# Latent attention: two rough products at once on half the rows, an earlier first norm, and three banks in the routing

**Profile.** How to read it: one execution, slowest core, us unless ns; L and a number is a source line. 1 busy time by engine, 2 the same in 40 slices (tenths; PEclk the granted TensorE clock), 3 DMA queues, 4 the chain that set the end, 5 groups by cost and what they waited for, 6 DMA issues and landing times. The chain is left out here.

```text
span 877.7 us, 14697 instructions
## 1 busy us (share of the span) xinstructions
PE 768.0 (88%) x4856; PEld 501.4 (57%) x4856; DVE 596.5 (68%) x1371; ACT 431.3 (49%) x774; POOL 435.2 (50%) x450
## 2 busy tenths in 40 slices
PE   4889999985998888958999999999999999885786
PEld 3445555554897568924554556565655556333676
DVE  3488888674665946727567878878877776525673
ACT  1434445413435553312475757575757666543653
POOL 2545444303242433520194949576666758573443
PEclk9899999996899998965699999999999999986899
DMA  6400000002000000000000000000000000000012
GB/s 204 121 6 1 1 0 1 2 1 54 1 1 16 1 5 9 2 27 0 1 1 1 1 1 1 1 0 1 0 0 3 1 1 1 1 1 1 1 37 60
DMA packets 18660, 12.52 MB, mean 14 GB/s; under 512 B 4434, under 2 KB 17473, under 8 KB 18474
## 3 DMA queue, kind: packets, MB, share of 16 engines
q1 hardware_dynamic: 18218, 11.65, 4.5%
q0 software_dynamic: 384, 0.13, 0.1%
HBM read 9.53 MB, written 2.11 MB: 13 GB/s over the span
## 5 line engine op out<-in xcount | busy, mean ns | idle before, releaser
L1911 DVE TENSOR_REDUCE a_top<-a_ps_m 128x1 f32<-128x512 f32 x256 | 166.8, 665 | 63.0 <-PE a_ps_m L1690 62.4
L1829 ACT ACTIVATE a_expo<-a_ps_s 128x512 f32<-128x512 f32 x256 | 149.7, 603 | 77.9 <-PE a_ps_s L1700 71.9
L1641 POOL TENSOR_TENSOR a_expo_sum<-a_expo_sum,a_expo 128x512 f32<-128x512 f32 x112 | 146.9, 1312 | 17.8 <-ACT a_expo L1829 6.3
L1690 PE MATMUL a_ps_m<-a_key_hi,a_q_hi 128*128 128x512 f32 x256 | 112.1, 445 | 10.7 <-DVE a_top L1911 7.9
L1699 PE MATMUL a_ps_s<-a_q_both,a_key_hi 128*128 128x512 f32 x256 | 112.6, 440 | 1.1 <-ACT a_expo L1829 0.6
L1641 POOL TENSOR_TENSOR a_expo_sum<-a_expo 128x512 f32<-128x512 f32 x56 | 71.9, 1284 | 72.1 <-ACT a_expo L1829 72.0
L1700 PE MATMUL a_ps_s<-a_q_hi,a_key_lo 128*128 128x512 f32 x256 | 103.1, 403 | 0.0
L791 DVE TENSOR_TENSOR masked<-ps_e,causal 128x512 f32<-128x512 f32 x128 | 79.1, 679 | 11.6 <-PE ps_e L560 11.6
L1880 DVE RECIPROCAL a_inverse<-a_total 128x64 f32<-128x64 f32 x128 | 66.3, 531 | 25.0 <-ACT a_total L1818 25.0
L1699 PEld LDWEIGHTS a_ps_s<-a_q_both,a_key_hi 128*128 128x128 f32 x256 | 49.3, 193 | 56.1 <-ACT a_expo L1829 39.9
L1690 PEld LDWEIGHTS a_ps_m<-a_key_hi,a_q_hi 128*128 128x128 f32 x256 | 51.6, 202 | 43.8 <-DVE a_top L1911 24.5
(11 more groups left out here) (334 smaller groups left out, 1589.9 us busy)
## 6 DMA issues: line engine op xcount, KB each, us to landing
x<-in_L_attn_x_dram SPq DMA_DIRECT2D x8, 256.0 KB, 2.9
gates<-gate_scratch SPq DMA_DIRECT2D x1, 2048.0 KB, 7.2
out_dram<-x SPq DMA_DIRECT2D x8, 256.0 KB, 2.3
wmod<-in_L_wmod_dram SPq DMA_DIRECT2D x2, 384.0 KB, 3.5
f_wo<-in_L_attn_W_O_dram SPq DMA_DIRECT2D x1, 512.0 KB
z_w<-in_L_ffn_w_dram SPq DMA_DIRECT2D x2, 256.0 KB
cos<-in_cos_dram SPq DMA_DIRECT2D x1, 256.0 KB
sin<-in_sin_dram SPq DMA_DIRECT2D x1, 256.0 KB
```

What stands on the lines that cost most here:

```text
L1641: eng.tensor_tensor(expo_sum[:, h % RING, :], expo[:, h % RING, 0, :] if t == 1 else expo_sum[:, h % RING, :], expo[:, h % RING, t, :], AL ...
L1690: eng.matmul(ps_m[n % 2][:, :], q_hi[:, p, h, t * P:(t + 1) * P], key_hi[:, p, :], start=True, stop=True).then_inc(rough, 1)
L1829: eng.activation(expo[:, h % RING, t, :], ps_s[n % 2][:, :], ACT.Exp, scale=SCALE).then_inc(expo_done, 1)
L1911: eng.tensor_reduce(top[:, n:n + 1], ps_m[n % 2][:, :], AX.X, ALU.max).then_inc(top_done, 1)
```

**Timings so far.**

| what | value |
|---|---|
| median of 3 runs | 877.46 us (876.09 to 879.47) |
| profiled execution, its span | 879.92 us, 877.7 us |
| busy over the span: TensorE, VectorE, ScalarE, GpSimd | 768.0, 596.5, 431.3, 435.2 us |
| 480 to 520 us, inside the rounds: the same four | 38.85, 33.38, 26.66, 30.47 us of 40 |
| granted clock 400 to 440 us (the first round's end among it) | 0.58 |
| granted clock 480 to 520 us | 1.00 |
| exact scores of tile 0 of heads 1, 2 and 3 in one round start at | 528.89, 532.43, 535.99 us |

**Computes.**

```python
# block 1, attention; 8 heads
c_q, c_kv = h_t @ W_DQ + b_DQ, h_t @ W_DKV + b_DKV
q = concat(c_q @ W_UQ + b_UQ, c_q @ W_QR + b_QR)           # per head
k = concat(c_kv @ W_UK + b_UK, h_t @ W_KR + b_KR)
p = softmax(q @ k.T / sqrt(128 + 32))                      # per head
out = (p @ (c_kv @ W_UV + b_UV)) @ W_O + b_O               # x = x + gate * out

# block 0, routing: softmax and top 4 of 8 experts, capacity by a cumulative sum
g = einsum('th,eih->tei', x, dyn_gate_w)
u = einsum('th,eih->tei', x, dyn_up_w)
y = einsum('tei,ehi->teh', silu(g) * u, dyn_down_w)
# before every part
(x - mean(x)) / sqrt(var(x) + 1e-5) * scale + shift
```

**Modification.**

- Rough products: each contracts over 64 rows instead of 128, tile t on rows 0 to 63 and tile t + 1 on rows 64 to 127, issued together at even t. A pair waits until both banks are reduced. In the round without a `back`, the two banks of the exact scores are used as well, four in turn. The product is half as large as before, and the factor of the shift goes from -0.5 to -1.0.
- First norm: statistics, rstd and normalisation of sample 0 move from the linear attention into the preparing block, and the load of x goes ahead of that of the modulation weights. The small gate-weight product moves between the projections of sample 0.
- Routing: three banks each for gate and up, VectorE multiplies 7 of 32 units and GpSimd 25 (with ScalarE copying the up half for each), the exponentials come earlier among the units, and the clearing of old semaphores moves behind GpSimd's last product.

```diff
+        def rough_bank(n, alone):
+            return (ps_m + ps_s)[n % 4] if alone else ps_m[n % 2]
...
-                def rough_scores(s, p, h, t):
+                def rough_pair(s, p, h, t, alone):
...
-                    eng.wait_ge(top_done, s * HT + max(n - 1, 0))
-                    eng.matmul(ps_m[n % 2][:, :], q_hi[:, p, h, t * P:(t + 1) * P], key_hi[:, p, :],
-                               start=True, stop=True).then_inc(rough, 1)
+                    eng.wait_ge(top_done, s * HT + (max(n - 2, 0) if alone else n))
+                    for half in range(2):
+                        rows = slice(half * DKV, (half + 1) * DKV)
+                        at = slice((t + half) * P, (t + half + 1) * P)
+                        eng.matmul(rough_bank(n + half, alone)[:, :], q_hi[rows, p, h, at], key_hi[rows, p, :],
+                                   start=True, stop=True).then_inc(rough, 1)
...
-                            if front is not None:
-                                rough_scores(front, p, h, t)
+                            if front is not None and t % 2 == 0:
+                                rough_pair(front, p, h, t, back is None)
...
-                                eng.tensor_reduce(top[:, n:n + 1], ps_m[n % 2][:, :], AX.X, ALU.max).then_inc(top_done, 1)
+                                eng.tensor_reduce(top[:, n:n + 1], rough_bank(n, back is None)[:, :], AX.X, ALU.max).then_inc(top_done, 1)
...
-                        eng.tensor_scalar(shift[:, :], ps_f[TOP % 2][0:HT, 0:P], -0.5, None, ALU.mult).then_inc(emptied[TOP % 2], 1)
+                        eng.tensor_scalar(shift[:, :], ps_f[TOP % 2][0:HT, 0:P], -1.0, None, ALU.mult).then_inc(emptied[TOP % 2], 1)
```

The first norm, in the preparing block (sync, GpSimd, VectorE):

```diff
+                w.load_x(eng, a, k, 0)
                 for l in range(2):
                     eng.dma_start(wmod[:, l, :], a[f"L{l}_wmod"]).then_inc(wmod_in, 16)
-                w.load_x(eng, a, k, 0)
...
-                eng.memset(w.minus_half[:, :], -0.5)
+                eng.memset(w.minus_half[:, :], -0.5).then_inc(half_ready, 1)
+                eng.wait_ge(half_ready, 1)
+                w.norm_rstd(eng, k, 0)
...
+                w.norm_stats(eng, k, 0)
                 eng.wait_ge(rows_done, 1)
...
                                          ALU.add, ALU.mult).then_inc(rows_ready, 1)
+                w.normalise(eng, k, 0)
```

The routing:

```diff
-FIRST_EXP, COUNTING, PREFIX, SECOND_EXP = 6, 21, 22, 28
+FIRST_EXP, COUNTING, PREFIX, SECOND_EXP = 4, 21, 22, 25
+BY_VECTOR = (9, 16, 22, 24, 26, 28, 30)
+BY_POOL = tuple(n for n in range(B * DYN_UNITS) if n not in BY_VECTOR)
...
-        ps_g, ps_u = ([m.ps(f"r_ps_dyn_{n}{i}") for i in (0, 1)] for n in "gu")
+        ps_g, ps_u = ([m.ps(f"r_ps_dyn_{n}{i}") for i in range(3)] for n in "gu")
...
-                    if n == 2 * DYN_UNITS:
-                        k.sweep(eng)
                     eng.wait_ge(silu_done, n + 1)
-                    eng.wait_ge(up_copied, n // 2 + 1)
...
+                    eng.wait_ge(up_copied, i + 1)
+                    eng.tensor_tensor(r.product(s, u), silu_g[:, n % 4, :], up_kept[:, i % 3, :], ALU.mult).then_inc(product_done, 1)
+                k.sweep(eng)
```

More of the change, by code:

```diff
@@ L89, in __init__ @@
         self.w_in, self.x_in = m.sem("w_in"), m.sem("x_in")
+        self.stats, self.moments = m.sb("stats", [P, T, 6]), m.sb("moments", [P, T, 2])
+        self.var_eps, self.rstd = m.sb("var_eps", [P, T]), m.sb("rstd", [P, T])
+        self.xn = m.sb("xn", [P, T, D])
+        self.stats_done, self.moments_done, self.ve_done, self.rstd_done, self.xn_done = (
+            m.sem(n) for n in ("stats_done", "moments_done", "ve_done", "rstd_done", "xn_done"))
         self.W_IN = 13 * 16
@@ L98, in load, with norm_stats, norm_rstd, normalise @@
             eng.dma_start(dst[:, :], a[name].rearrange("(d o) -> d o", o=1)).then_inc(self.w_in, 16)
+    def norm_stats(self, eng, k, s):
+        eng.wait_ge(self.x_in, s * 16 + 16)
+        layer_norm_stats(eng, lambda t: k.x[:, s, t, :], self.stats, self.moments, self.stats_done, self.moments_done, k.passed, s)
+    def norm_rstd(self, eng, k, s):
+        eng.wait_ge(self.moments_done, s + 1)
+        apart(eng, k.passed)
+        eng.tensor_scalar(self.var_eps[:, :], self.moments[:, :, 1], EPS, None, ALU.add).then_inc(self.ve_done, 1)
+        eng.wait_ge(self.ve_done, s + 1)
+        eng.tensor_tensor(self.rstd[:, :], self.var_eps[:, :], self.minus_half[:, :], ALU.pow).then_inc(self.rstd_done, 1)
+    def normalise(self, eng, k, s):
+        eng.wait_ge(self.rstd_done, s + 1)
+        for t in range(T):
+            last = eng.tensor_scalar(self.xn[:, t, :], k.x[:, s, t, :], self.moments[:, t, 0:1], self.rstd[:, t:t + 1],
+                                     ALU.subtract, ALU.mult)
+        last.then_inc(self.xn_done, 1)
     def load_x(self, eng, a, k, s):
@@ L121, in prepare @@
         step, rows_ready = m.sem("gate_step"), m.sem("rows_ready")
-        rows_stored = m.sem("rows_stored")
+        rows_stored, half_ready = m.sem("rows_stored"), m.sem("half_ready")
         with nc.Block() as block:
@@ L389, in linear_attention @@
         wg1T, wg = m.sb("wg1T", [8, P]), m.sb("wg", [P, D])
-        stats, moments = m.sb("stats", [P, T, 6]), m.sb("moments", [P, T, 2])
-        var_eps, rstd = m.sb("var_eps", [P, T]), m.sb("rstd", [P, T])
-        xn, hT = m.sb("xn", [P, T, D]), m.sb("hT", [P, N])
+        xn, hT = w.xn, m.sb("hT", [P, N])
         act = {n: m.sb("act_" + n, [P, N]) for n in ("q", "q_rot", "k", "k_rot")}
@@ L412, in linear_attention @@
         wg_t, wg_c, wg_m, w_ready = S("wg_t"), S("wg_c"), S("wg_m"), S("w_ready")
-        stats_done, moments_done, ve_done, rstd_done = S("stats_done"), S("moments_done"), S("ve_done"), S("rstd_done")
-        xn_done, turned, hT_done, k_tok_done = S("xn_done"), S("turned"), S("hT_done"), S("k_tok_done")
+        turned, hT_done, k_tok_done = S("turned"), S("hT_done"), S("k_tok_done")
         filled, emptied = [S("filled0"), S("filled1")], [S("emptied0"), S("emptied1")]
@@ L445, in _ @@
                 eng.wait_ge(w_in, W_IN)
[L447 to L452, removed]
                 def turn_by_position(s, i):
@@ L489, in step @@
                     if ahead is not None:
-                        norm_rstd(ahead)
+                        w.norm_rstd(eng, k, ahead)
                     if front is not None:
@@ L496, in late @@
                     late_rstd(s)
-                norm_rstd(0)
                 turn_by_position(0, 0)
@@ L502, in _ @@
                 raw.pool_setup(eng)
-                norm_rstd(1)
+                w.norm_rstd(eng, k, 1)
                 k.sweep(eng)
@@ L509, in _ @@
             def _(eng):
[L510 to L515, removed]
                 def turn(s, late):
-                    eng.wait_ge(xn_done, s + 1)
+                    eng.wait_ge(w.xn_done, s + 1)
                     if late is not None:
@@ L655, in _ @@
                 turn(0, None)
-                for n in (Q, Q_ROT, K, K_ROT, V, GATE):
-                    project(0, n)
+                eng.wait_ge(w_in, W_IN)
+                project(0, Q)
+                eng.wait_ge(w_ready, 1)
+                project(0, Q_ROT)
+                eng.transpose(ps_e[0][0:8, 0:P], wg1[:, :], k.ident[:, :]).then_inc(wg_t, 1)
+                project(0, K)
+                project(0, K_ROT)
+                eng.wait_ge(wg_c, 1)
+                eng.matmul(ps_e[1][:, 0:D], wg1T[:, :], wg2[:, :], start=True, stop=True).then_inc(wg_m, 1)
+                project(0, V)
+                eng.wait_ge(w_ready, 2)
+                project(0, GATE)
                 turn_k(0, 0)
@@ L663, in _ @@
             def _(eng):
[L664 to L667, removed]
                 def modulate(s):
@@ L742, in _ @@
                 modulate(0)
-                for n in (Q, Q_ROT, K, K_ROT):
-                    bend(0, n)
+                bend(0, Q)
+                bend(0, Q_ROT)
+                eng.wait_ge(wg_t, 1)
+                eng.activation(wg1T[:, :], ps_e[0][0:8, 0:P], ACT.Copy).then_inc(wg_c, 1)
+                bend(0, K)
+                bend(0, K_ROT)
+                eng.wait_ge(wg_m, 1)
+                eng.wait_ge(w_ready, 1)
+                eng.activation(wg[:, :], ps_e[1][:, 0:D], ACT.Copy).then_inc(w_ready, 1)
                 keep_values(0, 0)
@@ L759, in _ @@
                 last.then_inc(w_ready, 1)
-                def norm_stats(s):
-                    eng.wait_ge(x_in, s * 16 + 16)
-                    layer_norm_stats(eng, lambda t: k.x[:, s, t, :], stats, moments, stats_done, moments_done, k.passed, s)
                 def normalise(s):
-                    eng.wait_ge(rstd_done, s + 1)
                     eng.wait_ge(turned, s)
[L768 to L771, removed]
+                    w.normalise(eng, k, s)
                 def rotate(s, p, i):
@@ L820, in step @@
                     if ahead is not None:
-                        norm_stats(ahead)
+                        w.norm_stats(eng, k, ahead)
```

(61 more changed lines are left out.)

**Predicted.** It took VectorE to bound the first latent round, and ScalarE and VectorE the first half of the next seven. Savings of 6.5 + 2 + 3.5 + 2 = 14 us gave 863.5 us, between 853 and 873 us.

**Effect.** Run time went up by 0.84%.

The changed kernel takes 885.06 us (median of 8 runs, 882.26 to 887.87) against 877.46 us before (8 runs): ratio 1.0084, 95% interval 1.0061 to 1.0108. It is slower, by under 1%. The profiled execution took 885.62 us, its span is 883.8 us. TensorE and VectorE are busy for 766.6 and 595.0 us of it, nearly as before, ScalarE and GpSimd for 441.8 and 446.9 us, some 11 us more than before. All comparisons are of fast runs; of the four runs of the kernel in the first experiment one was fast, and the other three took 942.21 to 946.82 us at a lower mean granted clock (0.913 to 0.916 against 0.942).

What follows compares the result with a forecast made beforehand.

Steps and rivals of the forecast that it cites:

- The step that failed: Seven latent-attention rounds after the first: cheaper products near heads 4 to 6, less the two-bank wait; minus 0.3 us each, 2 us in all.
- The bound by ScalarE and VectorE: Seven rounds, first half: ScalarE 3.6 us, VectorE 3.7 us a head, heads 3.54 us apart, so cheaper products buy nothing there.
- The strongest way to the other side: Seven rounds: pairs empty both banks, VectorE idles about 0.6 us twice a head; kernel 886 us; slower overall had 0.06.
- The first round: Latent attention without exact scores: four banks keep VectorE busy, 0.88 us a head saved, about 6.5 us in all.
- The norm: Second block's start: statistics and normalisation move out, 4 us less a little for later modulation weights, 3.5 us saved.
- The routing: Routing with three banks: 2 us saved, since the clearing of semaphores moves behind its last product.

Runs made afterwards that it cites:

- the first experiment: Changed kernel, but in the seven rounds with a back each half-row rough product is issued alone and waits only for its own bank: 923.12 us.

**Why the prediction was wrong.**

The forecast was 863.5 us, 14 us faster; measured were 885.06 us against 877.46 us, 0.84% slower.

**The main cause: the rough products are issued in pairs in the seven rounds that also have exact scores.** Between the transfers of the first and the last shift these rounds took 325.1 us before and 344.6 us after, 19.6 us more; a full round went from 46.6 to 49.6 us. With the whole latent attention put back and the rest left changed, a full round took 46.6 us again and the kernel 870.5 us. The step that failed put these rounds at minus 0.3 us each, as a gain by cheaper products near heads 4 to 6 less a loss by the wait for both banks. The products were not cheaper, the wait was undersized, and the place of a pair in TensorE's order was put at nothing. Single changes of the kernel split the 3.0 us:

- *The half rows, 0.56 us a round.* With pairs of full-row products the rounds took 49.03 us and the kernel 880.1 us. The two half-row products of a pair do run at once, but TensorE changes between 128 and 64 rows for them: 0.32 us from the full matmul before to the pair, 0.43 us from the pair to the next and 0.34 us to the one behind, 1.09 us together, where two full products and the same two steps take four times 0.23 us. The saving that the change is built on is not there. The Trainium skill, page TensorEngine Tiling (Array Packing), section Key Properties, says that changing the tiling mode drains TensorE. The traces agree that the change costs time, and give 0.39 us for a change there and back around one product: with half-row products issued singly, 32 a round, the rounds took 55.0 us.
- *The wait for both banks, 1.16 us a round.* With full-row pairs whose products each wait for their own bank the rounds took 47.87 us and the kernel 874.3 us. The wait costs most in heads 6 and 7, where VectorE has a reciprocal after every reduction and stood idle between pairs: 2.28 us for two reductions and two reciprocals against 2.00.
- *The place, 0.98 us a round net.* With these pairs issued one exact score later, behind the second score, the rounds took 46.89 us and the kernel 871.9 us. In heads 0 to 3 TensorE's order is part of a loop: first score, rough product, correction, next query, second score, ScalarE's exponential and copy, first score of the next head. What stood before the second score set the length of a head: 3.54 us with one full product, 3.79 with two, 3.94 with a pair of halves, 3.49 with none. Heads 4 and 5 gained 0.9 us by the move too, and heads 6 and 7 lost 0.9 us.

The remaining 0.3 us of a round (46.89 against 46.58) was not followed further.

**The bound by ScalarE and VectorE.** The prediction added up durations per head, four exponentials and two copies on ScalarE (3.6 us), reductions and reciprocals on VectorE (3.7 us), found them near the 3.54 us of a head, and took from this that these engines set its length. That they came so near was chance. Instructions that follow each other on one engine overlap in the trace, and neither engine was full: VectorE waited 0.26 us for a rough product in heads 1 and 2 before the change, and ScalarE 0.33 us for a score. ScalarE's timeline of a head before, and the same place in the run with the pair behind the second score:

```profile
529.65 0.60 ACT L1829 ACTIVATE a_expo<-a_ps_s 128x512 f32<-128x512 f32 x1 [0.33 <-PE a_ps_s L1700]
530.15 0.59 ACT L1810 ACTIVATE a_q_both<-a_ps_f 128x512 fp32r<-128x512 f32 x1
```

```profile
522.80 0.60 ACT L1875 ACTIVATE a_expo<-a_ps_s 128x512 f32<-128x512 f32 x1 [0.51 <-PE a_ps_s L1744]
```

An exponential shown as 0.60 us long is followed 0.50 us after its start. With the later pair a head took 3.49 us, less than either sum, and ScalarE still waited 0.45 to 0.51 us. So a sum of durations per head did not show the bound: the order in which TensorE and ScalarE wait for each other did. Whether cheaper products alone would buy nothing in this half no run shows, since the half rows were not cheaper.

**The strongest way to the other side** was named with 886 us: pairs that empty both banks leave VectorE idle through a product's latency, some 22 us in all. The time came out nearly so (885.06 us), but by luck, since the mechanism holds only in part. In the seven rounds VectorE's idle time before reductions, ended by a rough product, rose by 10 us (from 54.9 to 64.9 us; in five of them from 33.8 to 41.7 us), and the wait is 1.16 of 3.0 us a round. In heads 0 to 3 it is worth next to nothing with full rows (3.79 us a head with it, 3.77 without), and the loss lay in TensorE's order.

**The gains were of the expected size in sum.** The first round was forecast 6.5 us shorter and was 5.2 us shorter, with heads of 2.70 us instead of 3.52. The early norm and the routing together, with the old latent attention put back, brought the kernel to 870.5 us, a ratio of 0.9906 (0.9876 to 0.9935) to the kernel before, about 8 us where 5.5 had been forecast. The norm was forecast at 3.5 us and is 3.0 us at the first projection (16.80 us instead of 19.82), but what is left of them where the mixture of experts starts cannot be told from single traces: 202.5 to 207.5 us in six traces with the changed code, 207.2 us before. The routing was forecast at 2 us: from its loads to the first use of its weights it took 57.3 us and takes 56.2 to 56.3 us in all six, and from there to the first rough product 65.2 us became 64.1 to 64.3 us. Where the rest comes from is not settled: in the traces compared, the shared expert, whose code is the same, was 2.9 us shorter, as told below.

**What to carry to other kernels.**

Two small matmuls that run at once are a gain only if what they cost at both ends is less than what they share (here 1.09 us against four times 0.23): read the starts of the instruction before, of the pair and of the two after, and not the group's busy time. Before instructions of a full engine are put together, look for the loop that sets the pace of a stage, and at which of its steps they would stand; the same pair cost 0.24 us a head ahead of the second score, and behind it nothing in heads 0 to 3. Durations added up per engine are no bound on a stage where they overlap; look for the idle time of the engine that is said to set the pace. A wait for two buffers at once takes away the half of double buffering that matters where the reader has work in between (here 1.16 us a round).

**What the runs showed of the hardware that was not expected.**

A change of the row count costs at both ends, about 0.1 us going in (0.32 us instead of 0.23), 0.2 us coming out (0.42 to 0.43 us) and 0.1 us at the step behind (0.34 us), and the weights of the next matmul are not loaded ahead across it (with single half-row products its load and the matmul itself both start at 530.96 us).

TensorE's clock moves by whole microseconds between executions of the same code. In the shared expert, which the change does not touch, the granted clock (third number from the end of a row, 0.50 for 1.2 GHz and 1.00 for 2.4 GHz) was at 1.2 GHz until 225 us before. In six traces whose code is the same up to there, of the changed kernel and of the five experiments, it rose at 217 to 226 us. TensorE had been busy for 3.2 to 5.0 us of the 5 us windows ahead of the rise, before the change and after it; one window of each trace, first before and then after:

```profile
220.00:225.00 5.00, 5.00 (x18) 4.42 (x19) 2.00 (x6) 0.60 (x1) 0.00 (x0) 0.50 0.02 3
```

```profile
220.00:225.00 5.00, 5.00 (x40) 4.74 (x39) 3.30 (x12) 2.46 (x5) 0.36 (x2) 1.00 0.01 3
```

The mixture of experts starts at 205.6 us in the changed kernel and, in five runs with the same code up to there, between 202.5 and 207.5 us, against 207.2 us before. From that start to the routing's loads it took 60.8 us in three of the six traces, in which the clock rose 11.6 to 11.9 us after the start, and 63.7 to 64.3 us in the other three, in which it rose 18.0 to 18.6 us after it; before the change these were 63.7 and 17.9 us. A single trace does not show a gain of 3 us there.

In the profiled execution with single half-row products (944.98 us) the clock stayed at 1.2 GHz until 461 us, through most of the first round with exact scores, though TensorE's records show it busy all the time, and that round took 67.9 us instead of 55.0:

```profile
446.00:456.00 10.00, 10.00 (x18) 4.52 (x17) 3.24 (x6) 4.07 (x7) 4.86 (x5) 0.50 0.00 0
```
